# A third array for the expert sums, and the two 64-row down products of a pair next to each other

**Profile.** One profiled execution on the slowest core, in us unless ns is written; L12 is line 12 of the kernel. 1 busy time (PEld: TensorE's weight loads), 2 busy tenths in 40 slices (PEclk: granted clock), 3 DMA queues, 4 the chain that ended last, 5 costly groups with the idle time before them and its releaser, 6 DMA issues.

```text
span 809.9 us, 12084 instructions
## 1 busy us (share of the span) xinstructions
PE 704.3 (87%) x3232; PEld 517.3 (64%) x3233; DVE 476.4 (59%) x1137; ACT 342.4 (42%) x492; POOL 455.2 (56%) x579
## 2 busy tenths in 40 slices
PE   5999999897839999999629999999999999988365
PEld 4778778676727888888518666666666666545122
DVE  5455345566625666666558777777677667654006
ACT  4233231333513333333315666666565545554105
POOL 1020323325322666676756777778888888887405
PEclk9999999999969999999859999999999999999768
DMA  9950400305156333343679999999999999999795
GB/s 358 371 213 0 156 2 27 131 7 202 66 193 210 121 109 129 128 133 124 226 258 328 320 292 315 283 292 305 307 307 288 308 296 303 314 296 248 135 336 229
DMA packets 80113, 175.43 MB, mean 217 GB/s; under 512 B 7624, under 2 KB 8142, under 8 KB 78544
## 3 DMA queue, kind: packets, MB, share of 16 engines
q1 hardware_dynamic: 60816, 125.78, 44.2%
q0 software_dynamic: 19264, 49.24, 24.1%
HBM read 130.54 MB, written 46.17 MB: 218 GB/s over the span
## 4 chain that ended last, share of the span: by engine, by line
PE 31%; DMA 22%; issue 18%; POOL 17%; DVE 7%; ACT 2%; POOLq 1%; SPq 0%; DVEq 0%; ACTq 0%
PE pb L575 11%; DMA y_d<-obuf,idx 10%; PE pb L790 5%; DMA y_d<-x1row,idx 5%; POOL gateT L1516 4%; PE pb L610 3%; POOL wgt L1525 3%; DMA raw<-y_d 3%; PE pb L700 2%; PE pb L816 2%; PE pb L813 2%; POOL y_d L1544 1%; DMA par<-par_h 1%; POOL chosen_d L1471 1%; PE pb L775 1%
## 5 line engine op out<-in xcount | busy, mean ns | idle before, releaser
L575 PE MATMUL pb<-parts 128*128 128x512 f32 x576 | 138.7, 397 | 13.5 <-ACT parts L1284 10.0
L1544 POOL DMA_INDIRECT y_d<-obuf,idx x64 | 108.2, 1690 | 45.0 <-issue 21.4
L575 PEld LDWEIGHTS pb<-parts 128*128 128x128 f32 x576 | 108.4, 191 | 36.7 <-ACT parts L1284 9.7
L700 PE MATMUL pb<-parts,z_hi 128*128 x456 | 112.9, 403 | 3.8 <-issue 2.6
L700 PEld LDWEIGHTS pb<-parts,z_hi 128*128 128x128 f32 x456 | 85.8, 191 | 25.1 <-issue 6.4
L1374 ACT ACTIVATE obuf<-pb,wgt 128x512 f32<-128x512 f32 x64 | 44.1, 688 | 107.0 <-DMA y_d<-obuf,idx 66.7
L1516 POOL DMA_INDIRECT gateT<-x_d,idx x48 | 65.4, 1363 | 25.5 <-issue 20.4
L813 PE MATMUL pb<-raw,hT 128*128 128x512 f32 x128 | 70.5, 632 | 2.6 <-ACT hT L1361 2.6
L816 PE MATMUL pb<-wrest,hT 64*128 64x512 f32 x128 | 71.8, 641 | 0.0
L790 PE MATMUL pb<-parts,x_r 128*128 128x384 f32 x256 | 55.7, 339 | 0.0
L1073 DVE TENSOR_TENSOR parts<-raw,z_hi 128x1536 f32 (+1 forms) x16 | 28.1, 1758 | 38.6 <-ACT z_hi L1345 38.6
(11 more groups left out here) (181 smaller groups left out, 1426.7 us busy)
## 6 DMA issues: line engine op xcount, KB each, us to landing
raw<-wffn_h SPq DMA_DIRECT2D x64, 768.0 KB, 8.2
raw<-wffn_h SPq DMA_DIRECT2D x32, 512.0 KB, 7.0
raw<-blocks_h SPq DMA_DIRECT2D x8, 1024.0 KB, 6.4
wrest<-wffn_h SPq DMA_DIRECT2D x32, 256.0 KB, 7.4
raw<-y_d SPq DMA_DIRECT2D x16, 512.0 KB, 7.3
xs_d<-z_raw SPq DMA_DIRECT2D x1, 4902.0 KB, 29.6
ubuf<-xs_d SPq DMA_DIRECT2D x19, 258.0 KB, 2.7
yT<-xs_d SPq DMA_DIRECT2D x19, 256.0 KB, 2.9
```

Of the source, the lines that this page charges most:

```text
L575: last = nc.tensor.matmul(bank[:, :], w[wp][:, k, m * P:(m + 1) * P], parts[:, bass.ds((b % 2) * BLOCK + xp + k * S, S)], start=(n + k == ...
L700: last = nc.tensor.matmul(bank[:, :], rows[xp][:, k * P:(k + 1) * P], parts[:, bass.ds(e * BLOCK + wp + k * D, D)], start=(n + k == 0), st ...
L1544: O.indirect_dma_start(y_d[y], bass.IndirectOffsetOnAxis(idx4[:, u, s:s + 1], 0), obuf[:, u % 2, s, :], None, bounds_check=T + P - 1, oob_ ...
```

**Starting point.**

| | before |
|---|---|
| median of 3 runs | 808.03 us (804.66 to 811.42) |
| profiled execution | 811.7 us, span 809.9 us |
| busy: PE, DVE, ACT, POOL | 87%, 59%, 42%, 56% |
| 440 to 580 us: ScalarE's scaling (L1374) waits for an add to land | 5.6 us in all |
| 580 to 740 us: the same wait | 51.7 us in all, 24 times, longest 4.5 us |
| 580 to 740 us: ScalarE waits for weights of gate and up (L1345, two of its four buffers) | 15.9 us in all |
| bytes moved, 440 to 500, 500 to 580, 580 to 660, 660 to 740 us | 319, 292, 304, 304 GB/s |

**Reference program.**

```python
probs = softmax(x @ gate_w.T);  w, sel = top_k(probs, 8);  w = w / sum(w)
# the first 128 tokens of each expert, in order; later ones are dropped
inp = xin[:, :CAP]                                            # (64, 128, 512)
h   = silu(einsum('ech,ehi->eci', inp, wg)) * einsum('ech,ehi->eci', inp, wu)
out = einsum('eci,eih->ech', h, wd)                           # (64, 128, 512)
g   = out_pad[eid, slot] * (w.reshape(-1) * valid)[:, None]
y   = zeros((T, H)).at[tok].add(g)
x   = layernorm(x + y)
```

**Change tried.** The adds go in turn to three arrays instead of two, except in the last four pairs, which use arrays 0 and 1 only (the last pair array 0 only). Array 2 is set to zero by a copy of the zeroed array 1 inside memory, early. The loops over pairs become two turns of twelve pairs. At the end three arrays are read back: array 2 after the down products of pair 27, array 1 after those of pair 29 and its adds, array 0 last. TensorE sums eight tiles of the three with one more product by the identity each, and VectorE makes eight more additions for the other tiles. In the down products the two 128-row products of a pair now come first and then the two 64-row ones, which use partitions 0 to 63 and 64 to 127 of the operands and different PSUM banks.

```diff
-        y_d = [nc.dram_tensor(f"y{s}_d", [T + P, D], F32, kind="Internal").ap() for s in range(2)]
+        y_d = [nc.dram_tensor(f"y{s}_d", [T + P, D], F32, kind="Internal").ap() for s in range(3)]
...
-        yodd = raw[:, 0:NT * D].rearrange("p (t d) -> p t d", t=NT)
-        ysum = raw[:, NT * D:2 * NT * D].rearrange("p (t d) -> p t d", t=NT)
+        ytwo, yone, ysum = (raw[:, n * NT * D:(n + 1) * NT * D].rearrange("p (t d) -> p t d", t=NT) for n in range(3))
...
-        def before_add(q, s):
-
-            if isinstance(q, int) and q >= LASTQ:
-                return 0, 16 * (LASTQ + 2 * (q - LASTQ) + s)
-            return s, 16 * q
+        TURN = 3 * U
+        assert NP == 2 * U + 2 * TURN
+
+        def add_of(i, n, s):
+
+            if n < NP - U:
+                return (2 * n + s) % 3, 8 * i + (2 * n + s) // 3
+            done = [(2 * (NP - U) + 2 - y) // 3 for y in range(3)]
+            if n < NP - 1:
+                return s, done[s] + n - (NP - U)
+            return 0, done[0] + U - 1 + s
...
+            sp.wait_ge(init_d, 80)
+            sp.dma_start(y_d[2].rearrange("(n p) d -> p n d", p=P), y_d[1].rearrange("(n p) d -> p n d", p=P)).then_inc(init_d, 16)
...
-            sp.wait_ge(added[1], 16 * LASTQ)
-            sp.wait_ge(dn3_done, 2 * (NP - U))
-            for n in range(NT // OT):
-                if n >= 2:
-                    sp.wait_ge(yo_l[n % 2], 16 * (n // 2))
-                sp.dma_start(yodd[:, n * OT:(n + 1) * OT, :],
-                             y_d[1][n * OT * P:(n + 1) * OT * P, :].rearrange("(n p) d -> p n d", p=P)).then_inc(yo_l[n % 2], 16)
-
-            sp.wait_ge(added[0], before_add(NP - 1, 1)[1] + 16)
+            for y in (2, 1):
+                sp.wait_ge(added[y], 16 * adds_to(y))
+                sp.wait_ge(dn3_done, 2 * (NP - U) if y == 2 else 2 * (NP - 2))
+                for t in range(0, NT, OT):
+                    if y == 1 or t >= 2 * OT:
+                        yo_landed(sp, y, t - 2 * OT)
+                    n = t // OT
+                    sp.dma_start((ytwo if y == 2 else yone)[:, t:t + OT, :],
+                                 y_d[y][t * P:(t + OT) * P, :].rearrange("(n p) d -> p n d", p=P)).then_inc(yo_l[n % 2], 16)
+
+            sp.wait_ge(added[0], 16 * adds_to(0))
             for g in range(NT // 2):
+                if g >= NT // 4:
+                    y_landed(sp, 2 * g - NT // 2)
...
                 for s in range(2):
                     nc.tensor.matmul(PB[5 + s][:, :], hT[:, s * P:(s + 1) * P], weights_at(raw, q, 2 * WUP + s * D, D),
                                      start=True, stop=False)
+                for s in range(2):
                     h0, h1 = s * FR, (s + 1) * FR
                     nc.tensor.matmul(PB[5 + s][:, :], hT[h0:h1, 2 * P:3 * P], wrest[h0:h1, rest_at(r)],
                                      start=False, stop=True).then_inc(dn3_done, 1)
...
             for t in range(PT):
-                pe.wait_ge(yo_l[t // OT % 2], 16 * (t // OT // 2 + 1))
-                nc.tensor.matmul(PB[t][:, :], ident, yodd[:, t, :], start=True, stop=False)
+                yo_landed(pe, 2, t)
+                nc.tensor.matmul(PB[t][:, :], ident, ytwo[:, t, :], start=True, stop=False)
             for t in range(PT):
-                pe.wait_ge(y_l[t // 2], 16)
+                yo_landed(pe, 1, t)
+                nc.tensor.matmul(PB[t][:, :], ident, yone[:, t, :], start=False, stop=False)
+            for t in range(PT):
+                y_landed(pe, t)
                 nc.tensor.matmul(PB[t][:, :], ident, ysum[:, t, :], start=False, stop=True).then_inc(sum_done, 1)
...
-            for n in range(2):
-                dve.wait_ge(yo_l[n], 16 * (NT // OT // 2))
+            for t in range(PT, NT):
+                yo_landed(dve, 1, t)
+                V.tensor_tensor(yone[:, t, :], yone[:, t, :], ytwo[:, t, :], ALU.add).then_inc(ysum_made, 1)
...
                     act_.wait_ge(dn3_done, 2 * q + s + 1)
-                    y, n = before_add(q - 2, s)
-                    wait_past(act_, added[y], n + 16)
+                    if n >= 2:
+                        y, m = add_of(i, n - 2, s)
+                        act_.wait_ge(added[y], 16 * m + 16)
...
-                    y, n = before_add(q, s)
-                    wait_past(pool, added[y], n)
+                    y, m = add_of(i, n, s)
+                    wait_past(pool, added[y], 16 * m)
```

More of the change, by code:

```diff
@@ L318, in decoder_kernel @@
             sem(n) for n in ("ta3_done", "hT_made", "dn3_done", "o_made"))
-        added = sems("added", 2)
-        y_l, yo_l, stored = sems("y_l", NT // 2), sems("yo_l", 2), sem("stored")
+        added = sems("added", 3)
+        y_l, yo_l, stored = sems("y_l", NT // 4), sems("yo_l", 2), sem("stored")
         stF_made, sum_done = sem("stF_made"), sem("sum_done")
@@ L352, in then @@
                 self.eng.wait_ge(self.s, self.k)
-        LASTQ = NP - 1
         OT = NT // 8
@@ L361, in on_pe, with y_landed, yo_landed, adds_to @@
             return t < PT or t % 2 == 0
+        def y_landed(eng, t):
+            eng.wait_ge(y_l[t // 2 % (NT // 4)], 16 * (t // (NT // 2) + 1))
+        def yo_landed(eng, y, t):
+            n = (2 - y) * (NT // OT) + t // OT
+            eng.wait_ge(yo_l[n % 2], 16 * (n // 2 + 1))
         def sum_of(t):
             return PB[t % PT][:, :] if on_pe(t) else ysum[:, t, :]
-        def before_add(q, s):
-            if isinstance(q, int) and q >= LASTQ:
-                return 0, 16 * (LASTQ + 2 * (q - LASTQ) + s)
-            return s, 16 * q
+        TURN = 3 * U
[7 more added lines that the diff above has]
+            return 0, done[0] + U - 1 + s
+        def adds_to(y):
+            return [sum(add_of(0, n, s)[0] == k for n in range(NP) for s in range(2)) for k in range(3)][y]
         def wait_past(eng, s, n):
@@ L531, in _ @@
                 load_turn(q, q % U, q // U)
-            sp.wait_ge(added[1], 16 * LASTQ)
-            sp.wait_ge(dn3_done, 2 * (NP - U))
-            for n in range(NT // OT):
-                if n >= 2:
-                    sp.wait_ge(yo_l[n % 2], 16 * (n // 2))
-                sp.dma_start(yodd[:, n * OT:(n + 1) * OT, :],
-                             y_d[1][n * OT * P:(n + 1) * OT * P, :].rearrange("(n p) d -> p n d", p=P)).then_inc(yo_l[n % 2], 16)
-            sp.wait_ge(added[0], before_add(NP - 1, 1)[1] + 16)
+            for y in (2, 1):
[8 more added lines that the diff above has]
+            sp.wait_ge(added[0], 16 * adds_to(0))
             for g in range(NT // 2):
+                if g >= NT // 4:
+                    y_landed(sp, 2 * g - NT // 2)
                 sp.dma_start(ysum[:, 2 * g:2 * g + 2, :],
-                             y_d[0][2 * g * P:2 * (g + 1) * P, :].rearrange("(n p) d -> p n d", p=P)).then_inc(y_l[g], 16)
+                             y_d[0][2 * g * P:2 * (g + 1) * P, :].rearrange("(n p) d -> p n d", p=P)).then_inc(y_l[g % (NT // 4)], 16)
             for t in range(NT):
                 sp.wait_ge(yn3_made, t + 1)
-                sp.dma_start(out_h[t * P:(t + 1) * P, :], yodd[:, t, :]).then_inc(stored, 16)
+                sp.dma_start(out_h[t * P:(t + 1) * P, :], ytwo[:, t, :]).then_inc(stored, 16)
             sp.wait_ge(stored, 16 * NT)
@@ L845, in _ @@
                 pe.wait_ge(yn3_made, t - PT + 1)
-                pe.wait_ge(yo_l[t // OT % 2], 16 * (t // OT // 2 + 1))
-                nc.tensor.matmul(PB[t - PT][:, :], ident, yodd[:, t, :], start=True, stop=False)
-                pe.wait_ge(y_l[t // 2], 16)
+                pe.wait_ge(ysum_made, t - PT + 1)
+                nc.tensor.matmul(PB[t - PT][:, :], ident, yone[:, t, :], start=True, stop=False)
+                y_landed(pe, t)
                 nc.tensor.matmul(PB[t - PT][:, :], ident, ysum[:, t, :], start=False, stop=True).then_inc(sum_done, 1)
@@ L1126, in indices, with additions @@
                 V.tensor_scalar(idx3[:, u, :], tok[:, :], float(T), cst[:, C_PD:C_PD + 1], ALU.add, ALU.min).then_inc(tok_made, 1)
[L1128 to L1132, removed]
+            def additions(i, n):
+                q, u = TURN * i + n, n % U
+                if n >= U:
+                    for s in range(2):
+                        y, m = add_of(i, n - U, s)
+                        dve.wait_ge(added[y], 16 * m + 16)
                 dve.wait_ge(tok_made, q + 1)
@@ L1148, in hidden, with pair @@
                                     PB[2 + s][:, FI + P:2 * FI], ALU.mult).then_inc(h_made, 1)
-            def pair(q, u, turn):
-                static = isinstance(q, int)
+            def pair(i, n):
+                static = isinstance(i, int)
+                q, u, turn = TURN * i + n, n % U, 3 * i + n // U
                 ch.clear()
@@ L1165, in pair @@
                 if not static or q + 1 < NP:
-                    additions(q + 1, (u + 1) % U)
+                    additions(i, n + 1)
             for q in range(U):
@@ L1182, in _ @@
             w_low(1, 1, 1)
```

(42 more changed lines are left out.)

**Predicted.** The prediction took the full DMA engines, about 304 GB/s, to bound the expert pairs beneath TensorE and ScalarE's waits for adds. It summed 808 - 7 (pairs) + 5 (end) = 806 us, range 793 to 817 us.

**Effect.** New time over old: 1.0094, so slower.

| | before | after |
|---|---|---|
| median of 20 runs | 807.64 us | 812.52 us |
| ratio after to before | | 1.0094, 95% interval 1.0074 to 1.0113 |
| profiled execution | 811.7 us, span 809.9 us | 812.49 us, span 810.4 us |
| busy: PE, POOL | 87%, 56% | 84%, 56% |

By the ratio the change made the kernel slower by 0.94%, 7.6 us. The ratios leave out slow runs, those more than 1.5% above the fastest of the same kernel, which takes seven of the twenty runs of before and none of after; the medians of all twenty differ by less, 4.9 us or 0.6%.

What follows compares the result with a forecast made beforehand.

Steps and rivals of the forecast that it cites:

- the two 64-row products run together: Down products of each pair: if both run together, one of them is removed, 1.06 us a pair, 34 us in all.
- the end: After the last pairs: another 4.2 MB read, 12 us of DMA, and eight more identity products, taken as 5 us more.
- 7 us won in the pairs: Expert pairs: only the last pair's lag behind its weights, about one pair, can be won, taken as 7 us.
- ScalarE's 51.7 us of waits for adds: Pairs from 580 to 740 us: ScalarE waits for adds to land, holding back GpSimd's gathers; about 10.6 us a pair.
- weights would hold the faster pairs: Expert pairs: faster pairs drain the ring of six pairs earlier, then wait for weights, 11.4 us of DMA a pair.
- the DMA engines are full at 304 GB/s: Under the expert pairs: engines full the whole time, 80 us carrying weights of only seven pairs, 11.4 us for each.

**Why the prediction was wrong.**

The prediction was 806 us, slightly faster; the kernel became slower, 812.5 us, a ratio of 1.0094.

**The main cause.** The change took work and waits off things that did not set the pace, and paid for it with more work. The pace of the expert pairs is set by GpSimd's stream of instructions, with the paced chain of weight loads right behind it. GpSimd issues two gathers, four small multiplications or powers and two adds for each pair, one after another. From the first add of a pair to that of the next lie 10.3 us in the mean over the first 28 pairs after the change, and 10.4 us before it, in one execution each; TensorE's own time fell from 9.7 to 8.75 us a pair, and that did not help. Before the change TensorE stood close to the same pace, as it was busy throughout from 440 to 580 us. The third array cost 0.90% (0.55 to 1.25%) by itself; the reordered products changed 0.14% (-0.19 to +0.48%), which is nothing. With the read of the third array and its sums left out, the loss fell from 0.94% to 0.44%, so about 4 us (1 to 7 us, an estimate from the two intervals) are the read and its sums.

**Right: the two 64-row products run together.** The 1.06 us for each of them became 1.05 us for both. The Trainium skill, "TensorE: Matmul & The Clock Gate", "Part 3: Packing small matmuls — row/col tiling", says that products on different row groups of the array can run concurrently; the trace agrees. Right too that this alone would not shorten the kernel: with the order changed alone the time stayed, and TensorE's weight loads waited 31.7 instead of 12.5 us for rows gathered into one of its buffers.

**Near in size, its place open: the end.** The prediction took 5 us for the end, for the further read under the last adds; leaving out the read and its sums gave back about 4 us. That the read slows the last adds isn't shown. In the chain at the end the last four adds took 8.1, 8.5, 6.4 and 4.6 us, together 27.6 us; without the read they took 6.6, 5.2, 5.1 and 5.1 us, together 22.0 us. But with the read and the old order of the down products they took 23.1 us, in the kernel before 24.2 us, and in the kernel before with only the early copy added 25.0 us. Single executions differ by as much as the effect.

**Wrong: 7 us won in the pairs.** This is the step that failed. The prediction took ScalarE's 51.7 us of waits for adds as holding GpSimd back, and gave the faster pairs a lag to win. ScalarE's wait is for its own output buffer, which comes free when the add of two pairs back has landed, whatever array that add went to. It did not shrink: from 455 to 740 us it was 57.3 us before and 87.4 us after. It cost little, as the result was ready when GpSimd came to it or nearly so: GpSimd's idle time put down to ScalarE was 6.0 us before and 5.3 us after. What counts is GpSimd's own wait for adds, and the profile puts that at 9.0 us in those 285 us: 11 pauses of 0.7 to 1.0 us. GpSimd pauses for the same 0.8 us ahead of the first add of a pair where the profile names no wait at all. With the third array the waits for adds went from the list, and all idle time ahead of the adds fell only from 30.7 to 29.5 us: the pauses stayed, under "issue". So there was about 1 us to win in these pairs, not 7. With nothing in the place of the 7 us the prediction's sum would have been 808 + 5 = 813 us; that this is near the measured 812.5 us is in part luck, as half of the loss is not accounted for. The lines of those instructions from 455 to 740 us, before and then after (count, then busy us, mean ns, idle before):

```profile
L1544 POOL DMA_INDIRECT y_d<-obuf,idx x54 | 91.4, 1693 | 30.7 <-issue 14.9 <-DMA y_d<-obuf,idx 9.0 <-ACT obuf L1374 6.0
```

```profile
L1580 POOL DMA_INDIRECT y_d<-obuf,idx x55 | 100.5, 1826 | 29.5 <-issue 22.3 <-ACT obuf L1408 5.3 <-PE pb L799 1.8
```

The add instructions were also longer after the change, 1826 ns against 1693 ns, but that is not shown to be its effect: with the reordered products alone they took 1824 ns, and in the kernel before with only the early copy added 1847 ns, one execution each.

**Wrong too: that weights would hold the faster pairs.** The prediction had the pairs drain the ring of weights and then wait for it. ScalarE's waits for gate and up weights, 19.6 us before from 455 to 740 us, are missing after, in the same stretch; GpSimd held the pairs before the weights could. Of ScalarE's waits before, and then all of them after (us in total, times, longest):

```profile
ACT obuf L1374 <- DMA y_d<-obuf,idx: 57.3, 27, 4.5
...
ACT z_hi L1345 <- DMA raw<-wffn_h: 8.9, 4, 2.8
ACT xres_r L1345 <- DMA raw<-wffn_h: 7.0, 3, 2.6
```

```profile
ACT obuf L1408 <- DMA y_d<-obuf,idx: 87.4, 38, 5.1
ACT obuf L1408 <- PE pb L841: 31.5, 15, 7.4
ACT x_r L1382 <- PE pb L799: 1.9, 3, 1.0
```

With GpSimd's powers left out the waits for weights were 78.5 us in that stretch. Weights are close behind all the same: with only the read at the end left out, the waits for them were 10.8 us.

**Wrong in its reason: "the DMA engines are full at 304 GB/s".** The engines' share was 1.0, but that is no bandwidth limit. With GpSimd's powers left out and the pacing of the weight loads off, 342 GB/s went through and the kernel took 0.9786 of the time before (784 against 804 us); with the pacing on, the same kernel moved 313 GB/s and took 0.9965 of it (803 against 807 us). With the powers and 30% of the weight bytes left out and the pacing on, the share was still 0.96 at 261 GB/s, and weights still held the pairs. What spaced the loads was SyncE, which waits for earlier loads to land before it issues another, with landings of 7.5 us for 768 KB and 6.0 us for 512 KB. The Trainium skill, "Perfetto Trace Analysis", "Identifying the Most-Contended Engine", says that the occupancy of the 16 DMA engines misleads and that their throughput against the memory's peak is to be used; these runs agree. "DMA: Bandwidth & Descriptors", "Specifications", in the same Trainium skill gives about 358 GB/s as the limit of memory for one core; the 342 GB/s of this run are a mean over 160 us, in which slices of 4 us reached 404 GB/s, so by this measurement 358 GB/s is no ceiling for this kernel, which runs on one core.

**How the two limits stand.** All against the kernel before: the kernel after is 1.0094. With GpSimd's powers left out it is 0.9965; with 30% fewer weight bytes 0.9997; with both 0.9806; with powers left out and the pacing off 0.9786; with all three 0.9509 (761 us). Of these only the last has TensorE busy nearly throughout, 218 of 220 us from 440 to 660 us, at about 8.6 us a pair. So TensorE's saving was real and hidden under two limits at once: the powers alone or the bytes alone gave about a quarter or a sixth of what all three give.

**What stays open.** Of the other 0.44%, the early copy has no shown share: added alone to the kernel before it gave 1.0019 (0.9983 to 1.0054). The adds spread over three arrays and the longer loops, two turns of twelve pairs, weren't tried by themselves. Nor do the traces place the loss: from the first to the last add lay 317.4 us before, 315.5 us after, and 309.4 us in the kernel before with only the copy added, whose pairs are those of before. Nor was the pacing switched off with GpSimd's work uncut, so what that alone would give isn't known.

**What to carry to other kernels.**

Before an engine's wait is priced, follow it one step further: does the engine that comes next arrive later anyway? And compare the length of its pause with pauses where no wait is named: here both were 0.8 us, and removing the wait left the pause. Look for the engine whose timeline has no waits for others in the stage, whatever its share of the whole span: here GpSimd, with 56% on the page and 10 us of instructions and short pauses in each pair. A full share of the DMA engines is not a full bandwidth; compare the GB/s with other stretches and look at what the issuer waits for. Where one cut gives little, cut two things at once before a theory is dropped: two limits side by side can hide each other (here 1.3% and 1.0% alone, 5.8% with both and the pacing off).

**What the runs showed of the hardware.**

- Two fp32 products of 64 rows by 512 columns on partitions 0 to 63 and 64 to 127, into different banks, issued one behind the other, took 1.05 us together. The whole group of four products fell by more than one 64-row product: from 574.25 to 578.42 before, 4.17 us, to 570.24 to 573.16 after, 2.92 us, so by 1.25 us. Before:

```profile
574.25 1.08 PE L813 MATMUL pb<-raw,hT 128*128 128x512 f32 x2
575.26 1.12 PE L816 MATMUL pb<-wrest,hT 64*128 64x512 f32 x2
...
578.42 0.55 PE L799 MATMUL pb<-cst,yT 128*128 128x128 f32 x3
```

  The two 128-row products took 1.87 us side by side and 1.01 + 1.06 us when a 64-row one stood between them. The Trainium skill, "TensorEngine Tiling (Array Packing)", "Key Properties", says that a change of tiling mode drains TensorE; the 0.2 us fits that, as there are two changes in a pair fewer, though no run takes out the changes alone.
- With 18.7 us (median) for a load of 768 KB to land instead of 7.5 us, the total rate rose from 313 to 342 GB/s. More loads in flight made each slower and all together faster.
- The DMA share over 500 to 660 us reads 0.95 at 257 GB/s, 0.96 at 261, 1.02 at 311 and 1.07 at 342 GB/s: a third more bytes move it by an eighth.
- GpSimd paused for 0.8 us ahead of the first add of a pair and 0.3 us ahead of the second, 0.83 and 0.31 us in the mean before and 0.77 and 0.31 us after, whichever releaser the profile named.
